# Gate logits as columns of the V and output matmuls, LN2 sums on ScalarE, another order in an image

### Which function is being tuned?

```python
x = x + conv(_ln_c(x), Wq, bq, Wk, bk, Wv, bv, Wo, bo, sigma)   # x: 8 x 16 x 16 x 256
t = _to_tokens(x)                                               # 2048 tokens of 256
t = t + ffn(_ln_t(t), gate_w, w1, w2, w3)

def conv(x, ...):   # per image, attention along rows and along columns
    q, k, v = x @ Wq.T + bq, x @ Wk.T + bk, x @ Wv.T + bv
    r_attn = softmax(q . k over the row    - gw * dist)
    c_attn = softmax(q . k over the column - gw * dist)
    return (r_attn @ v + c_attn @ v) @ Wo.T + bo

def ffn(xt, ...):   # 8 experts, inner size 1024
    probs = softmax(xt @ gate_w.T)
    weights, indices = top_k(probs, 2); weights /= weights.sum(-1)
    x1, x3 = silu(xt @ w1[e].T), xt @ w3[e].T
    out = sum over the two experts of weights * ((x1 * x3) @ w2[e].T)
```

### Which lines change?

The gate weights are centred over the 256 columns and multiplied with Wo in the setup (`u_mm`). Nine columns (eight experts and the mean) ride in the V matmul twice: once through the values, so that the output matmul also gives the attention's part of the logits, and once from the normalised input, for the residual's part. VectorE joins the two parts with two small operations for each 128 rows. LN2's mean comes from the ninth column; ScalarE sums the squares; GpSimd makes rstd and the normalised rows, which are only stored. The selection works on logits that are not yet divided by the standard deviation; the difference of the two best is multiplied by rstd2 afterwards. In an image's step the softmax's last part and the transposes of P go to the next step, the loop has fewer lags, and the last residual add is issued behind the selection. Units 4 to 9 of the first expert's weights are copied to `wT` by ScalarE and subtracted by GpSimd.

```diff
-VC = D + 2
+NG = E + 1
+CQ = D + NG
+VO = CQ + 1
+XC = VO
+VC = XC + NG + 1
+STAGED = 4, 10
@@ setup, TensorE
+            pe.wait_ge(bc_in, 16)
+            for c in range(KC):
+                transpose(bank[3][:, (c + 1) * P:(c + 2) * P], bo_bc[:, c * P:(c + 1) * P])
...
+            pe.wait_ge(gateT_ready, 1)
+            for ec in range(KC):
+                for fc in range(KC):
+                    ins = mm(bank[1][:, BG + ec * NG:BG + (ec + 1) * NG], wo_sb[:, fc, ec:D:KC], gateT[:, fc, :], *ends[fc])
+            ins.then_inc(u_mm, 1)
...
+            pe.wait_ge(u_ready, 1)
...
-                    mm(bank[4 + dc][:, 0:D], wv_sb[:, ec, cols], woT[:, ec, :], *ends[ec])
+                    mm(bank[4 + dc][:, 0:D + NG], wv_sb[:, ec, cols], woT[:, ec, :], *ends[ec])
...
+            for n in range(3 * KC):
+                ec = n % KC
+                lhsT, rhs = (bo_b[:, ec, :], gateT[:, ec, :]) if n < KC else (bv_bc[:, ec, :], woT[:, ec, D:D + NG])
+                mm(bank[6][:, BG:BG + NG], lhsT, rhs, n == 0, n == 3 * KC - 1)
@@ a step, TensorE: the order is now norm_t(i+1), S(i), P transposes(i-1), Q(i+1), O(i-1), V(i+1)
-            def gate(i, par):
-                pe.wait_ge(xn2T_ready, i - 2)
-                for m in range(M2):
-                    for k in range(KC):
-                        ins = mm(G[:, ((1 - par) * M2 + m) * E:((1 - par) * M2 + m + 1) * E], xn2T[:, k, m * P:(m + 1) * P],
-                                 gateT[:, k, :], *ends[k])
-                ins.then_inc(g_mm, 1)
...
-                if lags & OLDEST:
-                    pe.wait_ge(xn2_ready, i - 2)
-                    for c in range(KC):
-                        for m in range(M2):
-                            ins = transpose(PT[:, c * IMG + m * P:c * IMG + (m + 1) * P],
-                                                      xn2[1 - par][:, m, c * P:(c + 1) * P])
...
+                            ins = mm3(O[m][:, 0:VO], (pT_hi[:, c, cols], pT_lo[:, c, cols]),
+                                      (v_hi[(i - 1) % 2][:, c, :], v_lo[(i - 1) % 2][:, c, :]), c == 0, c == M2 - 1)
@@ VectorE
-                    moments(range(M2), lambda m: x_sb[:, bass.ds((i - 2) * M2 + m, 1), :].rearrange("p t d -> p (t d)"),
-                            st2, mv2[par], ln2_stats)
+            def expert_logits(i):
+                dve.wait_ge(o_mm, i + 1)
+                for m in range(M2):
+                    t = i * M2 + m
+                    ins = nc.vector.scalar_tensor_tensor(logits[:, t, :], O[m][:, D:D + NG], p_inv[:, m, 1:2], logits[:, t, :],
+                                                         ALU.mult, ALU.add)
+                ch.link(ins)
+
+            def joined(i):
+                dve.wait_ge(xb_ready, i + 1)
+                for m in range(M2):
+                    t = i * M2 + m
+                    nc.vector.tensor_scalar(off2[:, t:t + 1], logits[:, t, E:NG], mv1[:, t, 0:1], -1.0, ALU.add, ALU.mult)
+                    ins = nc.vector.scalar_tensor_tensor(x_sb[:, t, :], O[m][:, 0:D], p_inv[:, m, 1:2], x_sb[:, t, :], ALU.mult, ALU.add)
+                ins.then_inc(x2_ready, 1)
...
+                        nc.vector.scalar_tensor_tensor(logits[:, t, :], V[m][:, XC:XC + NG], std1[:, t:t + 1], bias_g[:], ALU.mult, ALU.add)
...
             nc.vector.tensor_tensor_scan(incl[:].rearrange("p e t -> p (e t)"), carry[:].rearrange("p e t -> p (e t)"),
                                          both[:].rearrange("p e t -> p (e t)"), 0.0, ALU.mult, ALU.add).then_inc(both_ready, 1)
+            joined(B - 1)
...
+                if h == 0:
+                    dve.wait_ge(e_exp, 1)
+                    ch.link(nc.vector.tensor_scalar(gw_sum[:], exp2[:], 1.0, None, ALU.add))
+                    ch.link(nc.vector.reciprocal(gw[:, 0, :], gw_sum[:]))
+                    nc.vector.tensor_tensor(gw[:, 1, :], exp2[:], gw[:, 0, :], ALU.mult).then_inc(gw_ready, 1)
...
-            first_lo(8, 10)
+            dve.wait_ge(prep_lo, STAGED[1])
+            first_lo(10, UNITS)
...
-            first_lo(10, UNITS)
@@ ScalarE
+            def square(i):
+                act.wait_ge(ln2_stats, i + 1)
...
+                    last = nc.scalar.activation(squares[:, m, :], x_sb[:, t, :], ACT.Square, bias=off2[:, t:t + 1], accum_out=sq2[:, t:t + 1])
+                last.then_inc(squared, 1)
...
+                    if STAGED[0] <= u < STAGED[1]:
+                        if u >= STAGED[0] + len(wT):
+                            act.wait_ge(prep_lo, u + 1 - len(wT))
+                        nc.scalar.activation(wT[u % len(wT)][:], FT[u % len(FT)][:], ACT.Copy).then_inc(staged, 1)
@@ GpSimd, behind the loop
+            with_bias(B - 1)
+            normed2(B - 4)
+            normed2(B - 3)
+            pool.wait_ge(prep_lo, STAGED[0])
+            for u in range(STAGED[0], 6):
+                staged_lo(u)
+            normed2(B - 2)
+            staged_lo(6)
+            normed2(B - 1)
+            pool.wait_ge(second_ready, 1)
+            nc.gpsimd.tensor_tensor(behind_s[:], behind[:], rstd2[:], ALU.mult).then_inc(behind_ready, 1)
+            for u in range(7, STAGED[1] - 1):
+                staged_lo(u)
```

More of the change, by code:

```diff
@@ L136, in build @@
         w2T_lo = [sb("w2T_lo0", [P, IC, D], F32R)]
+        wT = [sb(f"wT{n}", [P, 512]) for n in range(4)]
         lane_no = sb("lane_no", [P, P, PAIR], BF16)
@@ L169, in build @@
         qT_lo = sb1("qT_lo", [P, KC, IMG], F32R)
-        v_hi = [sb1(f"v_hi{n}", [P, M2, VC], F32R) for n in range(2)]
-        v_lo = [sb1(f"v_lo{n}", [P, M2, VC], F32R) for n in range(2)]
+        v_hi = [sb1(f"v_hi{n}", [P, M2, VO], F32R) for n in range(2)]
+        v_lo = [sb1(f"v_lo{n}", [P, M2, VO], F32R) for n in range(2)]
         gate_sb = sb1("gate_sb", [E, D])
-        gateT = sb1("gateT", [P, KC, E])
+        gate_sum = sb1("gate_sum", [E, 2])
+        gate_c = sb1("gate_c", [E, D])
+        gateT = sb1("gateT", [P, KC, NG])
+        bias_g = sb1("bias_g", [P, NG])
         m_hi = sb1("m_hi", [P, KC, D], F32R)
@@ L193, in build @@
         rstd1 = sb1("rstd1", [P, TT])
[L194 to L197, removed]
+        std1 = sb1("std1", [P, TT])
+        off2 = sb1("off2", [P, TT])
+        sq2 = sb1("sq2", [P, TT])
+        ve2 = sb1("ve2", [P, TT])
+        rstd2 = sb1("rstd2", [P, TT])
+        squares = sb1("squares", [P, M2, D])
         xn = [sb1(f"xn{n}", [P, M2, D]) for n in range(2)]
@@ L321, in rows2, with phase1 @@
             return bass.ds(i * M2, M2)
[L324 to L338, removed]
+        def phase1(step):
+            for i in range(-1, B + 1):
+                step(i, i + 1 < B, 0 <= i < B, i >= 1)
         def experts(eng, tile, packed=False, prep=True):
@@ L424, in store @@
                 return sp.dma_start(rows[bass.ds(image * IMG, IMG), :].rearrange("(t p) d -> p t d", p=P), src)
-            def step(i, par, lags):
-                if lags & OLDEST:
[L428 to L434, removed]
+            for i in range(B + 2):
+                if i < B:
+                    sp.wait_ge(x2_ready, i + 1)
+                    store(i, out, x_sb[:, rows2(i), :]).then_inc(x2_stored, 16)
+                if i >= 2:
+                    sp.wait_ge(xn2_ready, i - 1)
+                    store(i - 2, xn2_dram, xn2[i % 2][:]).then_inc(xn2_stored[i % 2], 16)
             with sp.Fori(1, E) as e:
@@ new lines, in with_bias, with normed2 @@
+            def with_bias(i):
+                view = x_sb[:, rows2(i), :]
+                nc.gpsimd.tensor_tensor(view, view, bo_bc[:].unsqueeze(1).broadcast_to([P, M2, D]), ALU.add).then_inc(xb_ready, 1)
+            def normed2(i):
+                pool.wait_ge(squared, i + 1)
+                apart(pool)
+                ch.link(nc.gpsimd.tensor_scalar(ve2[:, rows2(i)], sq2[:, rows2(i)], 1.0 / D, 1e-5, ALU.mult, ALU.add))
+                ch.link(nc.gpsimd.tensor_tensor(rstd2[:, rows2(i)], ve2[:, rows2(i)], half[:, rows2(i)], ALU.pow))
+                pool.wait_ge(xn2_stored[i % 2], (i // 2 + 1) * 16)
+                apart(pool)
+                ch.link(nc.gpsimd.tensor_tensor(xn2[i % 2][:], x_sb[:, rows2(i), :], off2[:, rows2(i)].unsqueeze(2).broadcast_to([P, M2, D]),
+                                                ALU.add))
+                nc.gpsimd.tensor_tensor(xn2[i % 2][:], xn2[i % 2][:], rstd2[:, rows2(i)].unsqueeze(2).broadcast_to([P, M2, D]),
+                                        ALU.mult).then_inc(xn2_ready, 1)
@@ L532, in _, with staged_lo @@
             pool.sem_inc(first_rstd, 1)
-            phase1(pool, step)
+            for i in range(1, B):
+                normed(i)
+                if i == 1:
+                    pool.wait_ge(bias_ready, 1)
+                    view = row_bias[:].rearrange("p (a w) -> p a w", w=W)
+                    ch.link(nc.gpsimd.affine_select(out=view, in_=view, compare_op=ALU.is_ge, fill=NEG, base=0,
+                                                    pattern=[[-W, P // W], [0, W]], channel_multiplier=1))
```

(182 more changed lines are left out.)

311 lines of the change are left out of this document (113 added, 198 removed).

### Where does the old version spend its time?

One profiled execution on the slowest core, in us unless ns is written; L12 is line 12 of the kernel. 1 busy time (PEld: TensorE's weight loads), 2 busy tenths in 40 slices (PEclk: granted clock), 3 DMA queues, 4 the chain that ended last, 5 costly groups with the idle time before them and its releaser, 6 DMA issues.

```text
span 489.8 us, 10074 instructions
## 1 busy us (share of the span) xinstructions
PE 454.9 (93%) x2895; PEld 400.3 (82%) x2896; DVE 294.4 (60%) x820; ACT 209.0 (43%) x560; POOL 275.8 (56%) x321
## 2 busy tenths in 40 slices
PE   5997999878899999999999999999999999999990
PEld 4997999766788888888878888888888888888870
DVE  4599999679765565566446645664764466444430
ACT  1244655550355455355345534553553355323320
POOL 8186775202467478478527852885687268623221
PEclk9699999859999999999999999999999999999996
DMA  7801121296087179367516841684575111111211
GB/s 235 313 1 47 65 80 51 75 177 121 23 146 149 33 119 166 60 109 132 105 21 107 137 99 21 107 148 88 97 117 118 32 20 28 32 29 24 31 21 11
DMA packets 81288, 42.77 MB, mean 87 GB/s; under 512 B 60808, under 2 KB 79120, under 8 KB 81008
## 3 DMA queue, kind: packets, MB, share of 16 engines
q1 hardware_dynamic: 73728, 32.64, 31.0%
q0 software_dynamic: 7088, 9.84, 11.9%
q10 hardware_dynamic: 448, 0.01, 0.1%
HBM read 33.30 MB, written 9.18 MB: 87 GB/s over the span
## 4 chain that ended last, share of the span: by engine, by line
PE 75%; DVE 16%; issue 3%; DMA 2%; ACT 1%; POOL 1%; SPq 0%; DVEq 0%; POOLq 0%
PE bank L1047 66%; PE bank L1044 10%; DMA wo_sb<-in_L_conv_Wo_dram 2%; DVE st L731 2%; DVE x_sb L843 1%; DVE s_col L821 1%; DVE qT_lo L869 1%; DVE p_col L862 1%; DVE v_lo L875 1%; DVE pT_lo L801 1%; DVE gates1h L962 1%; DVE bank L831 1%; DVE p_ratio L858 1%; DVE xnT_lo L769 1%; DVE lanes1h L947 1%
## 5 line engine op out<-in xcount | busy, mean ns | idle before, releaser
L1047 PE MATMUL bank<-w_hi,xgT_hi 128*128 128x512 f32 x288 | 122.8, 426 | 4.1 <-issue 4.0
L1047 PE MATMUL bank<-w_lo,xgT_hi 128*128 128x512 f32 x288 | 114.0, 396 | 0.0
L1047 PE MATMUL bank<-w_hi,xgT_lo 128*128 128x512 f32 x288 | 113.4, 394 | 0.0
L979 DVE TENSOR_TENSOR hid<-bank,gated 128x256 f32<-128x256 f32 x144 | 60.1, 418 | 79.8 <-ACT gated L691 79.7
L691 ACT ACTIVATE gated<-bank 128x256 f32<-128x256 f32 x144 | 55.4, 385 | 114.1 <-PE bank L1047 113.9
L983 DVE TENSOR_TENSOR hT_lo<-bank,hT_hi 128x256 fp32r<-128x256 f32 x144 | 59.8, 415 | 66.9 <-ACT hT_hi L695 66.9
L569 POOL DMA_INDIRECT out_dram<-y_sb,scatter_idx x36 | 58.0, 1612 | 74.5 <-DVE y_sb L990 56.3
L1047 PE MATMUL bank<-w2T_hi,hT_hi 128*128 128x256 f32 x288 | 87.0, 302 | 0.9 <-DVE hT_lo L983 0.9
L695 ACT ACTIVATE hT_hi<-bank 128x256 fp32r<-128x256 f32 x144 | 55.0, 382 | 75.4 <-PE bank L1044 75.4
L384 POOL TENSOR_TENSOR w_lo<-wT,w_hi 128x512 fp32r<-128x512 f32 x56 | 78.4, 1714 | 11.1 <-ACT w_hi L673 11.1
L1047 PE MATMUL bank<-w2T_lo,hT_hi 128*128 128x256 f32 x288 | 81.0, 281 | 0.0
(11 more groups left out here) (215 smaller groups left out, 730.7 us busy)
## 6 DMA issues: line engine op xcount, KB each, us to landing
raw<-in_L_ffn_w_dram SPq DMA_DIRECT2D x84, 256.0 KB, 5.0
raw<-in_L_ffn_w_dram SPq DMA_DIRECT2D x3, 1024.0 KB, 13.4
out_dram<-x_sb SPq DMA_DIRECT2D x8, 256.0 KB, 2.1
normed_tokens<-xn SPq DMA_DIRECT2D x8, 256.0 KB, 2.1
x_sb<-in_x_dram SPq DMA_DIRECT2D x2, 512.0 KB, 5.5
x_sb<-in_x_dram SPq DMA_DIRECT2D x1, 1024.0 KB, 10.9
xg<-normed_tokens,gather_idx POOLq DMA_INDIRECT x36, 2.8
out_dram<-y_sb,scatter_idx POOLq DMA_INDIRECT x36, 3.9
```

The costliest lines, as they stand in the source:

```text
L979: nc.vector.tensor_tensor(hid[q % 2][:], UP[q % 2][:, QW:2 * QW], gated[q % 2][:], ALU.mult).then_inc(hid_ready, 1)
L1047: return nc.tensor.matmul(ps, lhsT, rhs, start=start, stop=stop)
```

### How long did it take before?

| | |
|---|---|
| median of three runs | 490.38 us (489.73 to 492.22) |
| the profiled execution | 491.6 us, span 489.8 us |
| setup, 10.9 to 27.0 us | 16.1 us |
| one image of the loop in steady state | 8.00 us |
| selection starts | 103.96 us |
| first expert matmul | 125.57 us |
| TensorE, VectorE, ScalarE, GpSimd busy | 454.9, 294.4, 209.0, 275.8 us |

### What did the forecast say?

VectorE was taken to bound the image loop and TensorE phase two (354 us, unchanged). The sum was 490.4 - 1 + 2.8 - 7 + 1.7 - 0.7 = 486.2 us, range 481.5 to 489.0.

### Faster or slower?

The kernel now needs 4.1% more time.

The change makes the kernel slower: 511.19 us (508.65 to 511.37, 4 runs) against 490.06 us for the kernel before on the same chip (4 runs), a ratio of 1.041 (95% interval 1.0365 to 1.0455). The forecast was 486.2 us and a gain.

A forecast was written before the change was run, and what follows sets the result against it.

The forecast's parts named there:

- The image loop, forecast at 7.8 us an image: Image loop: an image falls from 8.00 to 7.8 us, 1 us saved over seven images.
- VectorE stays the bound: Image loop: VectorE, busy 7.57 us, still sets the time; it loses 1.2 us and gains about 1.0.
- 0.2 us saved in each of seven images: Image loop: 8.00 to 7.8 us an image, entered in the sum as -1 us.
- GpSimd has room: Image loop: ScalarE and GpSimd were said to have room; no cost was entered for them.
- The selection, forecast at +1.7 us: Selection: last residual add in its chain +0.7, gates' normalisation in VectorE's order waiting for the last rstd +1.
- The end of phase one, forecast at -7 us: Last residual add to selection, 8.1 us before: two operations would lead from last output matmul to selection, -7 us.
- The setup, forecast at +2.8 us: Setup, 16.1 us before: four transposes, ten to twelve small matmuls at 0.2 us each, a ScalarE round trip.
- phase two was held to be unchanged: Phase two: 354 us bound by TensorE, no change expected.
- Two weight units less ahead of the first tile, forecast at -0.7: Ahead of the first expert tile: two units of weight splitting leave VectorE, -0.7 us.
- A result of 491 us: Failure case: loop at 8.3 us an image, VectorE also waiting for output matmuls and ScalarE mid-step; setup costs 4 us.

### Why was the prediction wrong?

The main cause of the measured 21 us is that GpSimd's operations and VectorE's operations on SBUF shut each other out, in places where the change has moved them together. With the six weight subtractions taken off GpSimd alone, the kernel took 502.8 us instead of 511.2; the selection took 18.3 us instead of 23.0, and VectorE was busy in it for 16.5 us instead of 21.2 with the same operations. With GpSimd's rows also held back until VectorE has written `p_col`, the sum of the row and column softmax, in a kernel that took 500.7 us, the image loop took 61.0 us instead of 64.9. That makes 4.7 and 3.9 us, the second with the lower clock that followed the stall. Another 1.7 us stand in the timeline of the selection, beside GpSimd's rows of the last image: two operations of VectorE (`tile_f` and `lanes1h`) take 2.5 us together instead of 0.9. So 10.3 of the 19.7 us between the two profiles are this.

The rest: the steps' new order 3.8, the setup 3.7, the stretch with the first gather 3.4, the residual add and the gates in the selection about 1.2, the expert tiles 0.4; 3.1 us were gained in the tail. These are differences between single traces, and where nothing was edited they moved as well: over the nine traces of the changed kernel and its variants the setup took 18.6 to 21.6 us.

- **The image loop, forecast at 7.8 us an image from VectorE's sum.** That VectorE stays the bound was the step that failed. Its busy time stayed near (7.55 us; it had been 7.57), but the step takes 8.75, since the softmax's last part, moved to the head of the next step, has TensorE idle for 1.34 us, and VectorE waits 0.71 us for V at the end: the chain that ended last now runs from VectorE through 3.3 us of matmuls and ScalarE and back. The old order kept TensorE busy for all 8.00 us. The forecast's own step was also mis-added: 0.2 us saved in each of seven images is 1.4 us, not 1. Other orders gave 8.4 us at best, and part of it is not settled. A sum of one engine's operations is a bound from below, not a forecast, when the order of two engines changes.
- **GpSimd has room, it said; it was busy for 6.3 us of 8.** Its busy time was not the cost, and what its operations do to VectorE's stood at nothing in the sum: of the steps that failed, the costliest. In the second and third steps it ran beside `p_col`, which took 1.45 and 2.26 us instead of 0.62, and behind the longer of these TensorE fell to 1.2 GHz: 12.0 us for a step of 8.0.
- **The selection, forecast at +1.7 us, took +7.6.** The residual add in the middle of it and the gates' normalisation were seen, and are about 1.2 us of it. Six weight subtractions and the normalisation of two images on GpSimd beside VectorE's operations were not: 4.7 us went with the subtractions alone.
- **The end of phase one, forecast at -7 us.** The mechanism was right in its last part: between the last output matmul and the selection there are now two small operations, 0.4 us instead of 8.1. But that matmul itself starts 13.1 us behind the last V values and not 8.9, as two images' softmax parts and the transposes of raw weights stand ahead of it; 16 of these took 3.28 us at a granted clock of 0.54, and 2.08 at 1.00 in the kernel with the subtractions taken off GpSimd. So -3.1.
- **The setup, forecast at +2.8 us, was +3.7.** Right mechanism, wrong size: the four matmuls of the gate columns alone take 1.85 us, 0.46 each and not 0.2. The total is less certain than this, as said above.
- **The start of phase two, not in the forecast; phase two was held to be unchanged.** The last store of rows moved behind the selection, and the second expert's raw loads, which wait in the same queue, behind it. The first gather then took 7.2 us. With the loads ahead again it took 3.0, and the kernel 508.1. (The 354 us given for phase two in the forecast are a shorter stretch than the 364.2 from the first expert matmul to the end; neither is a term of the sum.)
- **Two weight units less ahead of the first tile, forecast at -0.7.** Two units still stand ahead of the first tile, 1.28 us before and after, since the two that left VectorE were followed by others. From the first expert matmul on the kernel took 0.4 us more, not less.
- **A result of 491 us was to mean that VectorE also waits for other engines within a step, so that a step takes 8.3 us, and that the setup costs 4 more.** This had the right form, but a steady step took 8.75 us and the third 12.0, and GpSimd was left out.

### What carries over to other kernels?

Before work is moved to an engine because it is idle, look at what its neighbour does in that stretch. In these traces GpSimd operations on SBUF of 1.0 to 1.4 us held up the VectorE operations with two SBUF inputs that began inside them (`p_col`, `eq`, `one`, `rows1h`, `lanes1h`), while a reduction kept its 0.29 us and V's low part, which has one input in PSUM, its 0.42. Where a kernel is a pipeline across engines, write down for each step which wait closes the round, and count a store queue in order with what stands behind it. A cure has the same rule: loads moved ahead in that queue took 3.2 us off the stretch with the gather, and cost a wait of 3.3 us in the selection, and of 5.3 with the collisions gone.

### What did the runs show of the hardware?

- A VectorE operation that began inside a GpSimd one ended just behind it: `eq` 113.00 to 114.09 beside one that ends at 113.93. Even `gw_sum`, a scalar operation on 16 columns, took 1.23 us instead of 0.17. GpSimd's operations on 128x512 kept their 1.04 us; `rstd`, begun inside an operation of VectorE, took 1.07 instead of 0.71.
- After 4.09 us idle TensorE came back at 1.2 GHz, with matmuls 0.21 us apart instead of 0.12. With 1.57 us idle in each step, the granted clock was 0.84 in every second step and 1.00 in the others; with 1.34 us in each it was 1.00 in all.
- The same 16 transposes took 3.28 us at a granted clock of 0.54 in one kernel's trace and 2.08 at 1.00 in another's, with no edit ahead of them. So a stage can differ by over 1 us between traces for this alone.
- A gather of 128 rows that takes 2.8 to 3.0 us took 7.2 beside 256 KB loads, while DMA moved 176 GB/s.
